# Low score products on half of the array's rows, two fills together, in an attention and expert block

**Trace summary.** How to read it: one execution, slowest core, us unless ns; L and a number is a source line. 1 busy time by engine, 2 the same in 40 slices (tenths; PEclk the granted TensorE clock), 3 DMA queues, 4 the chain that set the end, 5 groups by cost and what they waited for, 6 DMA issues and landing times.

```text
span 447.9 us, 12339 instructions
## 1 busy us (share of the span) xinstructions
PE 427.4 (95%) x4513; PEld 308.2 (69%) x4513; DVE 359.7 (80%) x995; ACT 349.4 (78%) x643; POOL 342.2 (76%) x305
## 2 busy tenths in 40 slices
PE   8989999899999999999999999998999989999994
PEld 4557777687877888778788787886866444554563
DVE  5978798688898889888888998998866778545567
ACT  4688999889899899989989979989846456743441
POOL 5677999997699986769999896874324894486692
PEclk9999999999999999999999999999999999999999
DMA  8466426658132694334349332257110000000001
GB/s 288 153 204 200 135 60 187 141 149 211 26 119 65 186 224 140 100 71 133 95 130 212 98 95 61 84 158 129 25 25 0 1 1 2 0 1 0 25 23 49
DMA packets 57020, 44.86 MB, mean 100 GB/s; under 512 B 35768, under 2 KB 48512, under 8 KB 56960
## 3 DMA queue, kind: packets, MB, share of 16 engines
q1 hardware_dynamic: 56352, 43.41, 35.9%
q10 hardware_dynamic: 608, 0.66, 0.4%
HBM read 23.93 MB, written 11.54 MB: 79 GB/s over the span
## 4 chain that ended last, share of the span: by engine, by line
PE 66%; POOL 12%; DVE 7%; issue 5%; ACT 4%; DMA 3%; SPq 2%; DVEq 0%; ACTq 0%; POOLq 0%
PE ps L574 11%; PE ps L489 10%; PE ps L491 9%; PE ps L490 9%; PE ps L555 5%; PE ps L557 5%; PE ps L820 3%; PE ps L598 3%; PE ps L602 3%; PE ps L600 3%; POOL raw L1686 2%; POOL rot L1686 2%; PE ps L850 2%; POOL rot L1705 2%; POOL on_l L1710 1%
## 5 line engine op out<-in xcount | busy, mean ns | idle before, releaser
L1392 DVE SCALAR_TENSOR_TENSOR pl<-ps,ph 128x512 f16<-128x512 f32 (+1 forms) x128 | 105.1, 821 | 21.9 <-ACT ph L1036 18.5
L1029 ACT ACTIVATE prob<-prob,least 128x512 f32<-128x512 f32 (+3 forms) x256 | 122.5, 554 | 0.0
L1384 DVE CUSTOM_DVE_ANT_0 prob<-ps,causal 128x512 f32<-128x512 f32 (+3 forms) x256 | 117.4, 484 | 5.1 <-PE ps L557 3.9
L1036 ACT ACTIVATE ph<-ps 128x512 f16<-128x512 f32 (+1 forms) x128 | 86.8, 700 | 20.2 <-PE ps L574 17.9
L574 PE MATMUL ps<-ident,prob 128*128 128x128 f32 x640 | 81.8, 274 | 0.7 <-DVE pl L1392 0.6
L555 PE MATMUL ps<-kT_h,qT 128*128 128x512 f16 (+3 forms) x256 | 76.2, 300 | 3.6 <-DVE least L1384 2.7
L574 PEld LDWEIGHTS ps<-ident,prob 128*128 128x128 f32 x640 | 68.9, 141 | 1.9 <-DVE pl L1392 1.3
L557 PE MATMUL ps<-kT_l,qT 128*128 128x512 f16 (+3 forms) x256 | 69.7, 299 | 0.0
L598 PE MATMUL ps<-vh,ph 128*128 128x65 f16 x640 | 64.9, 195 | 0.4 <-DVE pl L1392 0.4
L600 PE MATMUL ps<-vl,ph 128*128 128x64 f16 x640 | 64.9, 193 | 0.0
L602 PE MATMUL ps<-vh,pl 128*128 128x65 f16 x640 | 64.8, 193 | 0.0
(11 more groups left out here) (224 smaller groups left out, 998.7 us busy)
## 6 DMA issues: line engine op xcount, KB each, us to landing
spill<-rot SPq DMA_DIRECT2D x20, 512.0 KB, 3.2
wst<-chunks SPq DMA_DIRECT2D x30, 256.0 KB, 4.2
qT<-spill SPq DMA_DIRECT2D x15, 512.0 KB, 3.6
kT_h<-spill SPq DMA_DIRECT2D x6, 256.0 KB, 3.8
xs<-x SPq DMA_DIRECT2D x2, 512.0 KB, 5.7
oT<-wmod SPq DMA_DIRECT2D x2, 512.0 KB, 8.8
raw<-chunks SPq DMA_DIRECT2D x4, 256.0 KB, 4.8
out<-xs SPq DMA_DIRECT2D x4, 256.0 KB, 2.1
```

The costliest lines, as they stand in the source:

```text
L1029: act.activation(prob[:, m % 2, c], prob[:, m % 2, c], ACT.Exp, bias=least[:, m % 2, qt:qt + 1], scale=-1.0).then_inc(exp_done, 1)
L1384: ins = dve.tensor_tensor_reduce(prob[:, m % 2, at:at + w], ps[:, bank, off:off + w], causal[:, S - w:S], -1.0 / HD ** 0.5, 3.0e38, ALU.ad ...
L1392: dve.scalar_tensor_tensor(out=pl[:, m % 2, c], in0=ps[:, PT_BANK:PT_BANK + 3, :].rearrange("p a b -> p (a b)")[:, c], scalar=PROB_SCALE, ...
```

**Timings so far.**

| what | value |
|---|---|
| median of 3 runs | 451.76 us (448.95 to 453.52) |
| span of the profiled execution (its time in the profile) | 447.9 us |
| TensorE matmul busy | 427.4 us (95%) |
| VectorE busy | 359.7 us (80%) |
| ScalarE busy | 349.4 us (78%) |
| GpSimd busy | 342.2 us (76%) |
| chain that ended last | TensorE 66%, GpSimd 12%, VectorE 7%, issue 5%, ScalarE 4% |

**Computes.**

```python
q = apply_rope(q)
k = apply_rope(k)
k = jnp.repeat(k, groups, axis=1)
logits = jnp.einsum('bhqd,bhkd->bhqk', q, k) * scale
logits = jnp.where(causal, logits, jnp.finfo(dtype).min)
attn = jax.nn.softmax(logits, axis=-1)
out = jnp.einsum('bhqk,bhkd->bhqd', attn, v)
```

**Patch.** A query item after the first two is written in such a way that tiles 1 and 3 have their high part in partitions 64 to 127 and their low part in 0 to 63, tiles 0 and 2 the other way around. The keys' low part is copied into both halves. The low products of fill 0 (tile 3) then contract over rows 64 to 127 and those of fill 1 (tiles 2 and 0) over rows 0 to 63, in two banks. For heads 4 to 63 both fills are issued together, behind the first projection step (or behind the output sum in periods without a step). The maximum of the third fill goes ahead of the norm on VectorE from period 1 on. The third fill and the first four heads still contract over 128 rows. GpSimd takes the low parts of a query item in two operations instead of one.

The diff, cut to its core:

```diff
...
 FIRST_PERIOD = -3
 DIRECT = 3
 BEFORE = 20
+BEFORE_NORM = 1
 def steps_before(n):
...
         def q_slot(u, j):
             return (u % 2) * G + j
+        def paired(it):
+            return ITEMS[it][0] == "q" and it > 1
+        def by_tile(t, slot):
+            return t[:, slot].rearrange("p c (a b s) -> p (c a) b s", b=2, s=P)
+        def high_places(slot):
+            t = rot16[:, slot].rearrange("p h c s -> p (h c s)")
+            return bass.AP(t.tensor, t.offset, [t.ap[0], (2 * P, 4), (2 * S + P, 2), (1, P)])
+        def low_place_of(slot, b):
+            return rot16[:, slot, 1 - b].rearrange("p c (a b s) -> p (c a) b s", b=2, s=P)[:, :, b, :]
         def rotated(eng, it):
             if it < 2:
...
                     first = 1 if it == 0 else 0
                     for at in (0, HD):
                         sp.dma_start(kT_h[at:at + HD, n % 2, first:, :], rows[0:HD, first:]).then_inc(k_landed[n % 2], 16)
-                    sp.dma_start(kT_l[0:HD, n % 2, first:, :], rows[HD:P, first:]).then_inc(k_landed[n % 2], 16)
+                    for at in (0, HD):
+                        sp.dma_start(kT_l[at:at + HD, n % 2, first:, :], rows[HD:P, first:]).then_inc(k_landed[n % 2], 16)
             def transpose_outputs(p):
...
                     if m == 0:
                         pe.wait_ge(k_first, 96)
                     elif m == 4 or m % 16 == 0:
-                        pe.wait_ge(k_landed[sg % 2], 48 * (sg // 2 + 1))
+                        pe.wait_ge(k_landed[sg % 2], 64 * (sg // 2 + 1))
                 if m == 0 and f == 1:
                     pe.wait_ge(mod_sb, 2)
                 wait(pe, maxed, 3 * m + f - 1)
...
                                    start=False, stop=True)
                     off += w
                 mm.then_inc(s_done, 1)
+            def score_pair(m):
+                u, j = m // G, m % G
+                sg, kv = u // 4, u % 4
+                at = q_slot(u, j)
+                a, b = S_BANK + m % 2, S_BANK + (m + 1) % 2
+                pe.wait_ge(q_landed[u % 2], 16 * (u // 2 + 1))
+                if m == 4 or m % 16 == 0:
+                    pe.wait_ge(k_landed[sg % 2], 64 * (sg // 2 + 1))
+                wait(pe, maxed, 3 * m - 1)
+                pe.matmul(ps[:, a, :], qT[:, at, 3 * P:S], kT_h[:, sg % 2, kv, :], start=True, stop=False)
+                wait(pe, maxed, 3 * m)
+                pe.matmul(ps[:, b, 0:3 * P], qT[:, at, 2 * P:3 * P], kT_h[:, sg % 2, kv, 0:3 * P], start=True, stop=False,
+                          skip_group_check=True)
+                pe.matmul(ps[:, b, 3 * P:S], qT[:, at, 0:P], kT_h[:, sg % 2, kv, 0:P], start=False, stop=False,
+                          skip_group_check=True)
+                pe.matmul(ps[:, b, 3 * P:S], qT[0:HD, at, 0:P], kT_l[0:HD, sg % 2, kv, 0:P], start=False, stop=True,
+                          skip_group_check=True)
+                pe.matmul(ps[:, a, :], qT[HD:P, at, 3 * P:S], kT_l[HD:P, sg % 2, kv, :], start=False, stop=True)
+                pe.matmul(ps[:, b, 0:3 * P], qT[0:HD, at, 2 * P:3 * P], kT_l[0:HD, sg % 2, kv, 0:3 * P], start=False, stop=True,
+                          skip_group_check=True).then_inc(s_done, 2)
             def transpose_probs(m):
...
                 steps = range(steps_before(n), steps_before(n + 1))
                 for step in steps[:1]:
                     project(step)
+                if steps and G <= n + 3 < HEADS:
+                    score_pair(n + 3)
                 if n in XN2_AT:
                     pe.wait_ge(normed, n + 1)
                     transpose_rows(XN2_AT.index(n), PV_BANK, xn2, xnT_mm, T)
...
                     transpose_rows(1, 7, xn_f[:, 0:T], xnT_mm, B * T)
                 if n == 60:
                     gate_logits(0)
-                if n + 3 < HEADS:
+                if n + 3 < G:
                     scores(n + 3, 0)
                 if n >= 10 and n % 2 == 0 and n < HEADS - 2:
                     if out_bank(n) == PV_BANK:
...
                     output((n - 10) // 8, (n - 10) % 8 // 2, out_bank(n), range(2 if n in HALVED else 4))
                 if n - 1 in HALVED:
                     output((n - 11) // 8, (n - 11) % 8 // 2, out_bank(n - 1), range(2, 4))
+                if not steps and G <= n + 3 < HEADS:
+                    score_pair(n + 3)
                 for step in steps[1:]:
                     project(step)
-                if n + 3 < HEADS:
+                if n + 3 < G:
                     scores(n + 3, 1)
                 if n == -1:
                     modulation((10, 11), PV_BANK)
...
                 if it == 3:
                     for head in range(2):
                         act.wait_ge(q_first[head], 64)
-                act.activation(rot_h[:, it % 2, :, :], rot[:, it % 2, :, :], ACT.Copy).then_inc(rot_high, 1)
+                if paired(it):
+                    act.activation(high_places(it % 2), by_tile(rot, it % 2), ACT.Copy).then_inc(rot_high, 1)
+                else:
+                    act.activation(rot_h[:, it % 2, :, :], rot[:, it % 2, :, :], ACT.Copy).then_inc(rot_high, 1)
             def tile_out(i):
...
                     row_max(n + 2, 1)
                 if 0 <= n + 1 < HEADS:
                     probs_low(n + 1, 0)
-                if n >= 0:
+                if 0 <= n < BEFORE_NORM:
                     norm(n)
                 if 0 <= n + 2 < HEADS:
                     row_max(n + 2, 2)
+                if n >= BEFORE_NORM:
+                    norm(n)
                 for i in range(10, len(TILES)):
                     if TILES[i][0] == "v" and tile_period(i) + 1 == n:
                         value_low(i)
...
             pool.memset(eps[:, :], EPS).then_inc(k_ones, 1)
             pool.memset(ident[:, :], 0.0).then_inc(k_ones, 1)
             pool.memset(causal[:, :], 0.0).then_inc(k_ones, 1)
-            pool.memset(kT_l[:, :, :, :].rearrange("p a b c -> p (a b c)").bitcast(F32), 0.0).then_inc(k_ones, 1)
+            pool.memset(kT_l[:, 0, 0, :].bitcast(F32), 0.0).then_inc(k_ones, 1)
             pool.memset(vh[:, :, :, :, HD:HD + 1], 1.0).then_inc(k_ones, 1)
             for e in range(E):
                 pool.memset(rev[:, e:e + 1], float(E - e)).then_inc(k_ones, 1)
...
             def rotated_low(it):
                 pool.wait_ge(rot_high, it - 1)
-                pool.tensor_tensor(rot_l[:, it % 2, :, :], rot[:, it % 2, :, :], rot_h[:, it % 2, :, :], ALU.subtract)\
-                    .then_inc(low_pool, 1)
+                if paired(it):
+                    for b in range(2):
+                        high = rot16[:, it % 2, b].rearrange("p c (a b s) -> p (c a) b s", b=2, s=P)[:, :, b, :]
+                        ins = pool.tensor_tensor(low_place_of(it % 2, b), by_tile(rot, it % 2)[:, :, b, :], high, ALU.subtract)
+                    ins.then_inc(low_pool, 1)
+                else:
+                    pool.tensor_tensor(rot_l[:, it % 2, :, :], rot[:, it % 2, :, :], rot_h[:, it % 2, :, :], ALU.subtract)\
+                        .then_inc(low_pool, 1)
             def output_low(p):
                 pool.wait_ge(onh_ready, p + 1)
```

**After the run.** The edit cost 1.2% of the run time.

The changed kernel took 456.78 us (median; 455.42 to 457.38, 4 runs) beside 451.43 us (448.95 to 453.52, 4 runs) of the kernel before: a ratio of 1.0125, with a 95% interval of 1.0081 to 1.0169. It is slower by about 5 us. The profiled execution of the changed kernel, the slowest of its four, has a span of 455.6 us (its own time: 457.38 us), so the two spans differ by 7.7 us where the medians differ by 5.3 us.

What follows compares the result with a forecast made beforehand. The prediction took TensorE to set the pace through most of the head loop. Of 12.8 us saved at most, it counted 6.5 us and 2 us, together 8.5 us, as reaching the end: 443.5 us, range 437 to 450 us.

Steps and rivals of the forecast that it cites:

- TensorE sets the pace in the middle of the head loop: Through most of the head loop TensorE sets the pace; between 205 and 216 us the chain is TensorE alone.
- Two products on 64 rows run at once: Low products of the first two fills: both halves stream at once, shrinking from 0.43 to about 0.22 us per head.
- Three quarters and half of the gain reach the end: Three quarters over roughly 42 heads between 100 and 300 us (6.5 us), half over 18 others (2 us): 8.5 us.
- The norm's delay by half a microsecond is covered by the score pair ahead of the output sum: Norm moved behind a 0.42 us maximum; the score pair gives about 0.6 us of TensorE work to cover the delay.
- GpSimd's halved subtractions and the extra key transfers stay off the path: Two half-size GpSimd subtractions and extra key transfers should stay off the path; no size given.
- The strongest way to the other side: 64-row products stream successively, second fill waits about 0.2 us per head: about 464 us; slower by over 1%: chance 0.09.

**Why the prediction was wrong.**

It said 443.5 us (437 to 450); the kernel took 456.78 us, against 451.43 us before. A stretch is named here by two heads and runs from the start of the one's first transpose of probabilities to that of the other's; a period is the same from one head to the next.

- **TensorE sets the pace in the middle of the head loop.** This held. When two more changes of the rows per head were put in, every typical period between head 16 and 46 became longer by just what they cost on TensorE, 0.26 us: 0.20 us for the two changes and 0.06 us for a product of 128 columns that no longer ran beside another.
- **Two products on 64 rows run at once, which saves 0.21 us for each of 60 heads, 12.8 us at most.** The first half held: the two products start within 0.01 us of each other. The saving did not. This is the step that failed: the sum had no term for changing the rows. Each change between products over 128 rows and over 64 rows leaves a gap of 0.10 us in which no columns enter, one ahead of the pair and one behind it: 0.20 us per head against the 0.21 us gained. The three low products took 0.417 us per head in place of 0.434 us, so 0.017 us or 1 us over 60 heads was left. With the low products put back on 128 rows, and all else as changed, the kernel took 455.74 us, and the middle periods differed by 0.01 us. The Trainium skill says under "TensorEngine Tiling (Array Packing)", Key Properties, that "Mode switching requires drain". The trace is in line with it, with 0.10 us at each switch; whether that is a drain or a weight load that could not run ahead (0.09 to 0.10 us by its record), no run here tells.
- **Three quarters and half of the gain reach the end.** There was no gain to be shared out.
- **The norm's delay by half a microsecond is covered by the score pair ahead of the output sum.** This held while projection steps last: periods are as long as before there, except for three (those that start with heads 13, 29 and 45) that are 0.3 to 0.4 us longer. With only the maximum put ahead of the norm in the kernel before, the same three grow by 0.3 to 0.4 us more than their neighbours, too. In the changed kernel's trace VectorE's row from the maximum to the low probabilities has one operation more ahead of these three, the low part of a value tile (0.68 us); that it is the cause is read from the chain of waits at head 29, and no run moved it. The step failed from period 49 on, which the prediction did not look at by itself: its stretches of 50 us put both kinds of period into one average. Without a projection step the output sum stands ahead of the pair, and the loop from maximum over norm, low probabilities, transposes, values and scores back to the maximum sets the period: 4.10 us in place of 3.75 us. In the kernel before, the norm ran while the third fill's scores were landing. The old order put back from there on brought the stretch from head 50 to 62 down from 55.73 to 52.84 us (51.66 us before).
- **GpSimd's halved subtractions and the extra key transfers stay off the path.** Nothing speaks against it, but no run took them back alone: with both kept and the products on 128 rows, the stretch from head 16 to 46 was 142.57 us against 142.07 us before, and the two of the longer periods that lie in it make up more than that difference.
- **The strongest way to the other side** was said to be products that do not run at once, with waits in the middle, 464 us. The side was right, the way was not: they do run at once, and the loss is at the end of the head loop.

So the main cause of the measured outcome has two parts. The expected gain was eaten by two changes of the rows per head, 0.10 us each (shown by taking the 64 rows away, which changed nothing, and by two more changes, which cost 0.26 us per head with a small product that then ran alone). The loss comes from the order that was built around it: 4.07 us between heads 50 and 62, of which 2.89 us go when the old order is put back there. Another 0.9 us there is, by the trace, an operation of VectorE that runs into GpSimd, and about 1 us lies in the three longer periods. What stays open is why the kernel with the old order from period 49 on was still 3.4 us slower than the kernel before. Its stretches account for about 2 us: 1.2 us between heads 50 and 62, 0.35 us between 16 and 46, and 0.4 us between 0 and 16, if the run with the low products on 128 rows, whose clock did not fall there, is taken for that. A granted clock that falls more often does not explain all of it: executions with the same mean granted clock of 0.996 took 453.85 and 453.90 us with the old late order and 450.39 to 451.32 us in the kernel before, and the changed kernel's only one at 0.996 took 455.42 us. Of the kernel before, 10 of 30 executions had a mean granted clock of 1.0; of the changed kernel and the five variants of it that keep its order up to period 48, 6 of 40. That points to more falls with the change and does not settle it.

**What to carry to other kernels.**

Pack small contractions beside each other only where the products around them use the same rows, or where enough of them follow one another (an estimate from the two costs here; no run tried it): a pair of 512 columns gains 0.21 us and pays 0.20 us for going there and back. When a change moves work to where one limit has room for it, look for the stretches with another limit; the order that was nearly free in 48 periods cost 0.35 us in a typical one of the last. A small operation that can run while another's input is still landing belongs there: the norm ahead of the maximum filled such a gap.

**What the runs showed of the hardware.**

A tiny operation can wait for a whole operation of another engine. The timeline of the changed kernel has VectorE's operation on 128 x 4 numbers beside GpSimd's addition:

```profile
269.72 1.27 POOL L1752 TENSOR_TENSOR rot<-rot,raw 128x512 f32<-128x512 f32 x1
269.79 1.23 DVE L1331 TENSOR_SCALAR ve<-mv 128x4 f32<-128x4 f32 x1
```

It began, by the record, 0.07 us after GpSimd's and ended with it, 1.23 us later. In the kernel before, the same operation took 0.22 us, as it began at 266.39 us, when GpSimd's addition from 265.29 us was near its end. In all eight kernels, whenever it began, it ended 0.02 to 0.03 us after that addition. The Trainium skill, "SBUF — State Buffer", section "Who interferes with whom", says that VectorE's tensor_scalar can run in a mode in which it shares a pair of ports with GpSimd, and that the engine that issues first holds the pair for its whole instruction while the other is blocked; the trace agrees, with 1.23 us.

The granted clock of TensorE can fall behind a wait. Windows of the changed kernel:

```profile
core 0: us, PE busy (x) PEld busy (x) DVE busy (x) ACT busy (x) POOL busy (x), PEclk, DMA share, GB/s
84.00:88.00 4.00, 1.83 (x15) 0.95 (x14) 2.35 (x7) 4.00 (x9) 4.00 (x5) 1.00 0.84 195
88.00:91.40 3.40, 3.40 (x18) 3.04 (x17) 2.12 (x9) 1.17 (x3) 3.40 (x4) 0.50 1.02 258
```

From 88.0 to 91.4 us the clock was granted at 0.50, 1.2 GHz in place of 2.4. TensorE had started nothing for 2.55 us before that (84.16 to 86.71 us). The profiled execution of the kernel before has the same wait (2.56 us from 83.56 us) and no fall there; of six profiled executions with a wait of 2.55 to 2.60 us at this place, two show the fall. Head 0 to 16 took 1.4 us longer with the fall (77.36 us) than with the same order and no fall (75.94 us, low products on 128 rows).
